# A Mamba block with routed experts: the residual sum moved from VectorE to TensorE, and another operation for the shift of both normalisations

### What is the reference?

```python
def _layernorm(x, axis=-1, eps=1e-05):
    m = jnp.mean(x, axis=axis, keepdims=True)
    v = jnp.var(x, axis=axis, keepdims=True)
    return (x - m) / jnp.sqrt(v + eps)

# attention part (selective scan)
delta = jax.nn.softplus(dt_raw @ dt_proj_w.T + dt_proj_b)
y = _ssm_scan(x_conv, delta, A, B_ssm, C_ssm)   # h = exp(dt*A)*h + dt*u*B;  y = sum(h*C)
y = y + x_conv * D_skip
y = y * _silu(z)
out = y @ out_proj_w.T

# block
ga = (2 * (ga >= 0) - 1) * jnp.maximum(jnp.abs(ga), 0.25)
h = _layernorm(x, axis=-1) * (1 + ca) + sa
x = x + ga * _L0_attn_ref(h, ...)
h = _layernorm(x, axis=-1) * (1 + cb) + sb
x = x + gb * _L0_ffn_ref(h, ...)
```

### Which lines change?

- The output projection is made transposed (`w_out` stationary, channels on partitions), in part 5 instead of 6.5. ScalarE, not VectorE, multiplies it by the gate, now a column `mod_cols[:, 4]`, while it leaves PSUM.
- TensorE then writes the residual `x1` into a `side` bank (a float32 product with the identity) and adds the transposed gated output to it in the same bank (`xb0`, `xb1`, parts 6.5 and 7). ScalarE copies the sum back to `x1`. VectorE's `gate_out` and `add_out` are gone, and so is the load of `mod_bc`.
- The shift of both normalisations (minus mean times 1/std, 128x8) is a `tensor_reduce` with a product over the pair in `mv` instead of a `scalar_tensor_tensor` of two tiles; ScalarE leaves 1/std in the place of the variance in `mv`.
- In part 13 VectorE does the softplus of the next chunk ahead of the gate instead of behind it.
- The input projection moves from parts 5 and 5.5 to 5.5 and 6. The eight scatters of a chunk start in steps 5, 6, 6, 7, 7, 8, 8, 8 instead of 5, 6, 7, 7, 8, 8, 9, 9.

The diff, cut to its core:

```diff
@@ -56,7 +56,8 @@
            + [(11 + 3 * h, f"dt{h}{b}") for h in range(HALVES) for b in range(CH_B)]
            + [(15, f"du0{b}") for b in range(CH_B)])
 SCAN = [(6, f"du1{b}") for b in range(CH_B)] + [(12.5, f"yT0{b}") for b in range(CH_B)]
-FINISH = ([(3.5, f"yT1{b}") for b in range(CH_B)] + [(6.5, f"out{b}") for b in range(CH_B)]
+FINISH = ([(3.5, f"yT1{b}") for b in range(CH_B)] + [(5, f"out{b}") for b in range(CH_B)]
+          + [(6.5 + b / 2, f"xb{b}") for b in range(CH_B)]
           + [(12, f"hT{b}") for b in range(CH_B)]
           + [(13.5, f"hR{b}") for b in range(CH_B)] + [(14.5, f"logit{b}") for b in range(CH_B)])
...
@@ -69,7 +70,7 @@
 ROW_OF_T = BLK * RUN_OF_T
 SKEW = BLK // NEAR * (NEAR * ROW_OF_T + NEAR * RUN_OF_T)
 
-SCATTER_STEP = (5, 6, 7, 7, 8, 8, 9, 9)
+SCATTER_STEP = (5, 6, 6, 7, 7, 8, 8, 8)
 
 LAST_HC = (11, 13, 15)
...
@@ -440,11 +439,11 @@
             def turn(i, scan, prepare, finish, route):
                 f = i - 1
                 if finish:
-                    if not known(f, 1):
+                    if known(f, 1):
+                        sp.wait_ge(s_gcol, 4)
+                    else:
                         sp.wait_ge(s_x1out, 16 * f)
                     sp.dma_start(x1[:, :, :], x_v[f]).then_inc(s_xr, 16)
-                    sp.dma_start(mod_bc[:, :, :], mod_rows_d[bass.ds(f * CH_B, CH_B), 0:D].partition_broadcast(P)
-                                 ).then_inc(s_modbc, 16)
                 if prepare:
                     sp.wait_ge(s_hT, 2 * (i + 2))
 
...
@@ -638,11 +641,12 @@
                                           scale=a_neg[:, half, 2 * pair + s:2 * pair + s + 1])
                 last.then_inc(s_decay, 1)
 
-            def inverse_std(n, var, r, s_var, s_ln, s_done):
+            def inverse_std(n, m, s_var, s_ln, s_done):
+
                 act.wait_ge(s_var, n + 1)
-                act.activation(r[:, :], var[:, :, 1], ACT.Ln, bias=eps[:, 0:1]).then_inc(s_ln, 1)
+                act.activation(m[:, :, 1], m[:, :, 1], ACT.Ln, bias=eps[:, 0:1]).then_inc(s_ln, 1)
                 act.wait_ge(s_ln, n + 1)
-                act.activation(r[:, :], r[:, :], ACT.Exp, scale=-0.5).then_inc(s_done, 1)
+                act.activation(m[:, :, 1], m[:, :, 1], ACT.Exp, scale=-0.5).then_inc(s_done, 1)
 
             def take(banks, name):
...
-                if k in (5, 5.5):
-                    half = int(2 * (k - 5))
+                if k in (5.5, 6):
+                    half = int(2 * (k - 5.5))
                     for b in range(CH_B):
                         src = take(banks, f"in{half}{b}")
                         act.copy(xin[:, half, b, PAD:], src).then_inc(s_xin, 1)
...
             def finish_part(f, k, banks):
+                if k == 5:
+                    if known(f, 1):
+                        act.wait_ge(s_gcol, 4)
+                    act.wait_ge(s_dt, 2 * CHUNKS if is_last(f) else 2 * (f + 2))
+                    for b in range(CH_B):
+                        src, at = take(banks, f"out{b}"), bass.ds(f * CH_B + b, 1)
+                        act.activation(gated_out[:, b, :], src, ACT.Identity, scale=mod_cols[:, 4, at]).then_inc(s_ga, 1)
+                if k in (6.5, 7):
+                    b = int(k == 7)
+                    src = take(banks, f"xb{b}").rearrange("p (q d) -> p q d", d=D)
+                    act.copy(x1[:, b * (SEQ // P):(b + 1) * (SEQ // P), :], src).then_inc(s_x1, 1)
...
@@ -878,6 +893,14 @@
             dve.wait_ge(s_rows, 3)
             dve.scalar_tensor_tensor(mod_out, gate_sign, -1.0, gate_abs, ALU.add, ALU.mult
                                      ).then_inc(s_modrow, 1)
+            gain, wide, turned = mod_cols[:, 4, :], x1[:, 6, 0:BATCH], x1[:, 6, BATCH:2 * BATCH]
+            dve.scalar_tensor_tensor(wide, gain, -1.0, gain, ALU.mult, ALU.max).then_inc(s_gcol, 1)
+            dve.tensor_scalar(turned, gain, 0.0, 2.0, ALU.is_ge, ALU.mult).then_inc(s_gcol, 1)
+            dve.wait_ge(s_gcol, 2)
+            dve.tensor_scalar(wide, wide, 0.25, None, ALU.max).then_inc(s_gcol, 1)
+            dve.wait_ge(s_gcol, 3)
+            dve.scalar_tensor_tensor(gain, turned, -1.0, wide, ALU.add, ALU.mult).then_inc(s_gcol, 1)
+
...
-            def shifts(n, m, r, sh, s_r, s_done):
+            def shifts(n, m, sh, s_r, s_done):
                 dve.wait_ge(s_r, n + 1)
-                dve.scalar_tensor_tensor(sh[:, :], m[:, :, 0], -1.0, r[:, :], ALU.mult, ALU.mult).then_inc(s_done, 1)
+                dve.tensor_reduce(sh[:, :], m[:, :, :], AX.X, ALU.mult, negate=True).then_inc(s_done, 1)
...
@@ -963,33 +986,12 @@
                     dve.tensor_tensor(yg[:, parity(i), half, t0], side[:, banks.bank(name), 0:SEQ // 2].bitcast(BF16),
                                       zs[:, parity(i), half, t0], ALU.mult).then_inc(s_yg, 1)
 
-            def gate_out(f, b, banks):
-
-                tiles, name = slice(b * SEQ // P, (b + 1) * SEQ // P), f"out{b}"
-                dve.wait_ge(s_full[banks.bank(name)], banks.full(name))
-                dve.tensor_tensor(gated_out[:, tiles, :], side[:, banks.bank(name), :].rearrange("p (q d) -> p q d", d=D),
-                                  mod_bc[:, b:b + 1, :].to_broadcast([P, SEQ // P, D]), ALU.mult).then_inc(s_ga, 1)
-
-            def add_out(f, b):
-
-                tiles = slice(b * SEQ // P, (b + 1) * SEQ // P)
-                dve.wait_ge(s_ga, 2 * f + b + 1)
-                dve.tensor_tensor(x1[:, tiles, :], x1[:, tiles, :], gated_out[:, tiles, :], ALU.add).then_inc(s_x1, 1)
-
             def finish_part(f, k, banks):
-                if k == 7:
-                    dve.wait_ge(s_xr, 16 * (f + 1))
-                    dve.wait_ge(s_modbc, 16 * (f + 1))
-                    gate_out(f, 0, banks)
-                    add_out(f, 0)
-                    gate_out(f, 1, banks)
-                if k == 7.5:
-                    add_out(f, 1)
                 if k == 8:
                     dve.wait_ge(s_x1, 2 * (f + 1))
                     moments(f, x1, stat2, mv2, s_stat2, s_mv2)
                 if k == 10.5:
-                    shifts(f, mv2, rstd2, shift2, s_rstd2, s_shift2)
+                    shifts(f, mv2, shift2, s_rstd2, s_shift2)
                     rows_free(dve, f)
                     dve.tensor_copy(rows_of_chunk(f)[:, :, D:HEAD].bitcast(I32), number_all[:, bass.ds(f * TT, TT)].unsqueeze(2)
...
@@ -1085,8 +1087,6 @@
                         route_part(i - 2, part, banks)
                     if part == 4 and finish:
                         gate(i - 1, 1, banks)
-                    if part == 13 and scan:
-                        gate(i, 0, banks)
                     if finish:
                         finish_part(i - 1, part, banks)
                     if scan:
@@ -1094,6 +1094,8 @@
                     if prepare:
                         early_part(i + 2, part)
                         prepare_part(i + 1, part)
+                    if part == 13 and scan:
+                        gate(i, 0, banks)
                     if finish:
                         soft_part(i - 1, part, banks)
...
@@ -1280,16 +1282,26 @@
                     ins.then_inc(s_full[banks.bank(name)], 1)
 
                 tiles = SEQ // P
-                if k == 6.5:
+                if k == 5:
                     pe.wait_ge(s_yg, 4 * (f + 1))
                     for b in range(CH_B):
                         dst = claim(banks, f"out{b}", i, i + 1, f)
-                        for q in range(tiles):
-                            t0 = (b * tiles + q) * P
-                            for half in range(HALVES):
-                                last = pe.matmul(dst[:, q * D:(q + 1) * D], yg[:, parity(f), half, t0:t0 + P], w_out[:, half, :],
-                                                 start=half == 0, stop=half == HALVES - 1)
+                        for half in range(HALVES):
+                            last = pe.matmul(dst, w_out[:, half, :], yg[:, parity(f), half, b * SEQ:(b + 1) * SEQ],
+                                             start=half == 0, stop=half == HALVES - 1)
                         done(last, f"out{b}")
+                if k in (6.5, 7):
+                    b = int(k == 7)
+                    dst = claim(banks, f"xb{b}", i, i + 1, f)
+                    if b == 0:
+                        pe.wait_ge(s_xr, 16 * (f + 1))
+                    pe.matmul(dst, ident_f[:, :], x1[:, b * tiles:(b + 1) * tiles, :].rearrange("p q d -> p (q d)"),
+                              start=True, stop=False)
+                    pe.wait_ge(s_ga, CH_B * f + b + 1)
+                    for q in range(tiles):
+                        last = pe.matmul(dst[:, q * D:(q + 1) * D], gated_out[:, b, q * P:(q + 1) * P], ident_f[:, :],
+                                         start=False, stop=q == tiles - 1, is_transpose=True)
+                    done(last, f"xb{b}")
                 if k == 12:
                     for b in range(CH_B):
```

(51 more changed lines are left out.)

1 line of the change is left out of this document (removed).

### What does the profiler show before the change?

One profiled execution on the slowest core, in us unless ns is written; L12 is line 12 of the kernel. 1 busy time (PEld: TensorE's weight loads), 2 busy tenths in 40 slices (PEclk: granted clock), 3 DMA queues, 4 the chain that ended last, 5 costly groups with the idle time before them and its releaser, 6 DMA issues.

```text
span 1090.2 us, 21400 instructions
## 1 busy us (share of the span) xinstructions
PE 743.0 (68%) x6964; PEld 640.1 (59%) x6964; DVE 955.4 (88%) x1345; ACT 650.5 (60%) x925; POOL 742.7 (68%) x410
## 2 busy tenths in 40 slices
PE   3256767775776677577756766687665673699995
PEld 1046656565656565466555655565555662699995
DVE  2689799988999899989999999999999884488895
ACT  4675758777675776686677666767664512233331
POOL 1056679776886788678867876787689624267665
PEclk9668889988988898899889988997899775799998
DMA  2540084029513931491149116911790357444452
GB/s 65 216 94 20 6 225 119 16 63 213 128 45 93 251 79 45 118 250 46 52 131 249 34 45 153 227 34 57 164 205 30 76 178 225 131 132 141 129 140 63
DMA packets 97870, 127.78 MB, mean 117 GB/s; under 512 B 18256, under 2 KB 74912, under 8 KB 97824
## 3 DMA queue, kind: packets, MB, share of 16 engines
q1 hardware_dynamic: 90848, 109.05, 39.9%
q0 software_dynamic: 6400, 17.34, 4.4%
q10 hardware_dynamic: 576, 0.79, 0.2%
HBM read 96.15 MB, written 26.80 MB: 113 GB/s over the span
## 4 chain that ended last, share of the span: by engine, by line
DVE 32%; issue 16%; PE 12%; ACT 9%; DVEq 2%; POOL 2%; SPq 1%; DMA 1%; ACTq 0%; POOLq 0%
DVE h L1070 21%; ACT decay L637 3%; PE y L1442 3%; PE drive L1429 3%; PE y L1355 2%; DVE shift L904 2%; PE drive L1335 2%; DVE x L977 2%; DVE dt L917 1%; ACT h L657 1%; DVEq L1143 1%; POOL sorted_d L558 1%; DVE du_parts L928 1%; DVE e_dt L970 1%; DVE uz L963 1%
## 5 line engine op out<-in xcount | busy, mean ns | idle before, releaser
L583 POOL TENSOR_TENSOR h<-h,c_rep 128x1024 f32<-128x1024 f32 x250 | 577.6, 2315 | 240.5 <-DVE h L1070 236.1
L1070 DVE TENSOR_TENSOR_SCAN h<-decay,drive 128x512 f32<-128x512 f32 x512 | 585.9, 1198 | 36.8 <-PE drive L1335 31.0
L637 ACT ACTIVATE decay<-dt,a_neg 128x1024 f32<-128x1024 bf16 x256 | 278.6, 1144 | 135.5 <-DVE h L1070 133.1
L1355 PE MATMUL y<-ident_f,h 128*128 128x128 f32 x2048 | 304.0, 298 | 19.8 <-ACT y_sb L770 16.8
L1335 PE MATMUL drive<-diag,duT 128*128 128x128 bf16 x2048 | 174.3, 234 | 162.1 <-DVE h L1070 161.5
L1355 PEld LDWEIGHTS y<-ident_f,h 128*128 128x128 f32 x2048 | 251.1, 155 | 23.2 <-ACT y_sb L770 9.0
L1335 PEld LDWEIGHTS drive<-diag,duT 128*128 128x128 bf16 x2048 | 137.3, 105 | 210.8 <-DVE h L1070 164.6
L599 POOL DMA_INDIRECT out<-h2T,ids x72 | 91.1, 1266 | 62.6 <-DVE h2T L1171 45.9
L843 ACT ACTIVATE uz<-drive 128x512 f32<-128x512 f32 x72 | 43.0, 598 | 84.4 <-PE drive L1429 82.9
L1429 PE MATMUL drive<-decay,c_rep 128*128 128x128 f32 x576 | 68.8, 279 | 0.7 <-ACT decay L834 0.7
L558 POOL DMA_INDIRECT sorted_d<-h,slot_i x56 | 58.8, 1050 | 14.1 <-issue 11.2
(11 more groups left out here) (152 smaller groups left out, 883.0 us busy)
## 6 DMA issues: line engine op xcount, KB each, us to landing
c_rep<-c_rows_d SPq DMA_DIRECT2D x64, 512.0 KB, 10.2
diag<-diag_d SPq DMA_DIRECT2D x112, 256.0 KB, 12.0
decay<-sorted_d SPq DMA_DIRECT2D x72, 128.0 KB
decay<-sorted_d SPq DMA_DIRECT2D x72, 64.5 KB
x_sb<-x_in SPq DMA_DIRECT2D x9, 512.0 KB, 3.7
diag_d<-h SPq DMA_DIRECT2D x16, 256.0 KB, 12.0
x<-x_in SPq DMA_DIRECT2D x8, 512.0 KB, 16.0
h<-x SPq DMA_DIRECT2D x7, 512.0 KB, 4.0
```

Source lines behind the costliest of these rows:

```text
L583: pool.tensor_tensor(hk, hk, c_rep[:, pair, :, b * SEQ:(b + 1) * SEQ], ALU.mult).then_inc(s_hc, 1)
L637: last = act.activation(decay[:, DECAY_SLOT[k], s, :], dt[:, half, :], ACT.Exp, scale=a_neg[:, half, 2 * pair + s:2 * pair + s + 1])
L1070: last = dve.tensor_tensor_scan(h[:, k % H_RING, s, t0], decay[:, DECAY_SLOT[k], s, t0], pairs[:, :, s], 0.0, ALU.mult, ALU.add)
L1355: last = pe.matmul(y[:, b, q * P:(q + 1) * P], h[:, k % H_RING, s, t0:t0 + P], ident_f[:, :], start=first and q == 0, stop=final and q == ...
```

### How long did it take before?

| what | value |
|---|---|
| time, median of 3 runs (lowest to highest) | 1096.07 us (1094.44 to 1097.32) |
| time of the profiled execution | 1091.99 us |
| its span | 1090.2 us |
| VectorE (DVE) busy | 955.4 us, 88% of the span |
| TensorE (PE) busy | 743.0 us, 68% |
| GpSimd (POOL) busy | 742.7 us, 68% |
| ScalarE (ACT) busy | 650.5 us, 60% |
| mean granted TensorE clock | 0.877 of full speed |

### What was predicted before the run?

VectorE, busy 105.2 of 110 us, was taken as the bound. 25.5 + 10.8 + 18.3 = 54.6 us off it, some 15 us back in waits: 1096 - 55 + 15 = 1056 us, range 1036 to 1083.

### What happened to the run time?

The kernel now needs 1.5% less time.

The kernel after takes 1079.58 us (median of 4 runs, 1078.47 to 1079.97) against 1096.07 us before (1094.44 to 1097.32). The ratio is 0.9849 with a 95% interval of 0.9832 to 0.9866: 16.5 us faster, where 40 us were forecast. The time lies inside the stated range, but the gain is less than half of the one forecast.

What follows compares the result with a forecast made beforehand.

Steps and rivals of the forecast that it cites:

- What bounds the kernel: VectorE bounds the kernel where the change acts, busy for 105.2 us in a stretch of 110 us, about one turn.
- 15 us: Extra waiting expected before VectorE's scans, on top of about 36.8 us in the whole span: some 15 us more.
- the 54.6 us reckoned: Busy time VectorE loses in sum, nearly all inside the turns: 25.5 + 10.8 + 18.3 = 54.6 us.
- Additions and gate products, 36.3 us: Sixteen residual additions (25.5 us) and sixteen gate products (10.8 us) leave VectorE for TensorE and ScalarE.
- The shifts, 18.3 us: Seventeen VectorE shifts, long ones read as waits for GpSimd, fall from 21.7 to 3.4 us as reduces, saving 18.3 us.
- The order of softplus and gate, "a microsecond or two at most": Order of softplus and gate on VectorE, together with the earlier scatters: worth a microsecond or two at most.
- The other side: Output projection's chain over ScalarE delays TensorE in parts 5 to 7, eight times over 7 us: 1102 us; slower 0.08.

### Why was the prediction wrong?

**What bounds the kernel.** The prediction took VectorE, busy for 105.2 of 110 us, as the bound, and counted what leaves it as time won less 15 us. VectorE lost 60.4 us of busy time, even more than the 54.6 us reckoned, but 16.5 us were won. This step failed. The waits took its place: the scans' idle time rose by 33.9 us, from 36.8 to 70.7 us, where 15 us more were expected. VectorE's idle time as a whole rose by 48.4 us. Most of what was gained comes instead from the order of two VectorE instructions, softplus and gate, which the prediction priced at a microsecond or two and left out of its sum. The Trainium skill, page "Perfetto Trace Analysis", section "Identifying the Most-Contended Engine", says to take the engine with the highest occupancy as the bottleneck and to improve it first. The trace agrees that VectorE is that engine (88% of the span). What the improvement is worth the measurement decides: 60.4 us less of its busy time gave 16.5 us. With 53.2 us less, the residual sum and the gate moved and nothing else changed, nothing was gained; with the order of softplus and gate changed alone, which took 10.7 us off the softplus, the gain was 1.2%.

**Additions and gate products, 36.3 us.** The prediction counted them as leaving the critical engine; this is its largest mis-sized term. With the residual sum and the gate moved alone the kernel took 1096.3 us against 1097.1 beside it (ratio 1.0016, 0.9984 to 1.0048): nothing. With everything changed but this it took 1081.2 us against 1099.7 (0.9843), the whole gain. Two reasons were found. First, the engines run in program order, and ScalarE's copies of y bind part 10: TensorE waits 3.70 us for them after the change, the scan 2.79 us. (A turn has 16 steps of two parts, numbered 0 to 15.5; y is the sum over the states, copied out of PSUM.) With these copies put ahead of other work of ScalarE, the changed kernel took 1065.4 us (0.9754 to before), though 1.4 of the 2.3 us that part 10 lost came back in part 10.5. Second, the moved work costs something where it went: with the additions merely left out, without anything in their place, the kernel before took 1084.4 us against 1097.1. How much of that difference is the work itself and how much the clock behind it isn't separated.

**The shifts, 18.3 us.** The reading that the long ones wait for GpSimd was right; the shift went from 21.7 to 2.5 us. But only five of seventeen were long, and with the residual sum moved and the old operation kept all but one were short too: they took 4.4 us. With the additions merely left out, five were still about 2.95 us long. So the 18.3 us of the shifts and the 36.3 us of additions and gates aren't two savings to be added up in time. The step that they count toward the end failed: with the shift changed alone the kernel took 1098.5 us against 1097.1 (0.9976), and with everything but the shift 1077.4 us against 1099.7 (0.9805). The second run doesn't test the long shifts, as the moved sum shortens them anyway; it shows that the operation doesn't matter in the changed kernel.

**The order of softplus and gate, "a microsecond or two at most".** This step failed most clearly: the softplus of the next chunk placed ahead of the gate is the main cause of the gain. With the gate first, GpSimd's product of 2.14 us is under way when the softplus comes, and this takes 2.73 us; with the softplus first it takes 1.20 us. That makes 1.5 us in each of the seven turns that prepare a next chunk, 10.7 us in all (all softplus together fell from 29.9 to 19.2 us). Alone the order brought 1.2% (1091.0 us against 1099.7, ratio 0.9879). Taken out of the change it left 1096.4 us against 1099.7 (0.9975, 0.9944 to 1.0005), no gain clear of noise. The row that foretold it was in the trace before: a softplus of 1868 ns on the mean, where the product behind it, over the same 128x1024 elements, took 1197 ns.

**Where the rest came and went: the clock.** With everything changed but the order, parts 5 to 12.5 of a turn were 1.6 us shorter than before, but parts 14 to 15.5 took 15.6 us instead of 13.4. Their length goes with TensorE's granted clock in the 14 us behind part 13.5: 17.2 us at 0.51 in turn 3, 13.4 us at 0.82 in turn 4 of that same kernel. The changed kernel has such a turn too: at 0.63 instead of 0.88, its turn 4 took 105.5 us, where turns 2, 3, 5 and 6 took 102.7, 102.6, 102.6 and 102.1. That the order keeps the clock up isn't shown: the kernel before has the gate first and 0.81 to 0.82 there in each of turns 2 to 6. That the clock makes these parts longer is read from the windows; no run held the clock and changed the rest. The Trainium skill, page "TensorE: Matmul & The Clock Gate", Part 1, says that the clock is binary and falls to 1.2 GHz when the array was idle. The traces agree on the two levels: every record of the granted clock is 0.5 or 1.0 of full speed. TensorE's busy time just ahead doesn't tell the turns apart: 5.47 of 8.90 us and 5.64 of 7.40 us where the clock then fell, but also 4.58 of 8.90 us where it stayed at 0.82.

**The other side.** The danger named, a new chain over ScalarE that holds TensorE up, was real but smaller than 7 us a turn: parts 6 and 10 lost 1.5 and 2.3 us. The wait of part 10 wasn't in the parts that the prediction named (5 to 7). It didn't make the kernel slower: with the residual sum and the gate moved alone the time stayed the same.

### What carries over to other kernels?

Before counting busy time off the fullest engine as won, ask in each part of the loop which in-order chain of the other engines ends there, and take the part's time from it. A two-input VectorE instruction beside a GpSimd product was cheapest here where it was issued just ahead of the product (1.20 us instead of 2.73): look for instructions whose mean is well above that of others of their size, and change their place before their operation. When several parts are changed at once, leave each out once as well as running it alone: here the moved sum and the new shift each brought nothing alone and could each be left out without a loss, and each made the long shifts short, so that neither pair of runs prices that by itself.

### What did the runs show of the hardware?

- A VectorE instruction that waits for GpSimd can wait for two of its products on end: the shift that came 0.27 us into the first ended 0.02 us after the second, 3.99 us for work of 0.14 us. By these times it was not let in between the two.
- The block works the other way too: GpSimd's product took 3.03 us instead of 2.14 when the softplus had started 0.16 us ahead of it.
- The time of one and the same kernel goes with TensorE's granted clock, although VectorE is the busiest engine: runs of the kernel with the shift alone changed took 1083.74 us at a mean clock of 0.879 and 1099.84 us at 0.864. Which of the two makes the other isn't shown by the mean.
